# One-hot rows moved from VectorE to GpSimd, the copies of their sums from VectorE to ScalarE, in a small language-model tower

## The chip, the cores and the metric

One core of a Trainium2 chip runs the whole program, one launch. The metric is the device time in microseconds. Five engines work side by side, each through its own queue in order: TensorE (PE; its weight loads are shown apart as PEld), VectorE (DVE), ScalarE (ACT), GpSimd (POOL) and SyncE (SP, which issues most DMAs). They are ordered only by semaphores: an instruction can raise one when it ends, and an engine's queue can wait for a value.

## The reference

The input is a table of 32 rows of 128 token numbers below 16. A tower of two layers works on it with a model width of 128:

```python
h = _L0_tok_ref(x, emb_table, proj_w, proj_b)                 # 89 columns of embedding, 39 of a projected spectrum
h = h + _L0_attn_ref(_layernorm(h), q_w, kv_w)                # 8 heads, rows of the other half of the batch as keys
h = h + _L0_ffn_ref(_layernorm(h), ...)                       # top 64 of 512, top 128 of 256, top 64 of 512
h = h + _L1_attn_ref(_layernorm(h), Wq, Wk, Wv, Wg, bg, A, sink, v_null)   # gated cumulative queries, causal
h = h + _L1_ffn_ref(_layernorm(h), ...)                       # 16 experts, the best 2 of each token
```

The second attention needs, within each chunk of 64 positions, running sums over the positions (`jnp.cumsum(gi * qi)`).

## The kernel before

The first layer has no position in it, so rows of the same token and the same spectrum frame are equal. There are 48 kinds (`KINDS`, 3 frames by 16 tokens) in each of the 32 batch rows, and the first attention and the first feed-forward layer work on kinds: 1536 rows, 12 tiles of 128 (`NT`), tile `hd`. The second attention goes back to positions by matmuls with one-hot matrices.

Two families of one-hot tiles are made for that. `SPOTS` lists 10 pairs of a batch row (mod 8) and a tile of kinds that it touches, and for each there are 4 matrices of 128x128, one for each group of 8 batch rows. `spots` (line 265, GpSimd, in the first attention) says which kind stands at which position. `hot_l` is the same matrix turned: its partition is the position, its column the kind, made by comparing `row_no` (0 to 127 along the row) with `code_n` (a number for each position, line 282). `row_sums(n)` on TensorE multiplies 8 of these by `run_h`, a constant matrix of running sums, into PSUM banks 6 and 7; the result is copied to `sums` in SBUF, and banks 6 and 7 are used again for the next 8. `sums` is read only in the second attention.

The program is a row of blocks. At the end of a block all engines meet: each drains its queue, and none begins the next block before the last has come. The block of the first attention begins at line 217, that of the first feed-forward layer at line 648, that of the second attention at line 1198.

In the first attention GpSimd has little to do: it adds the frame to the tokens (line 269), takes a power for each of four groups (line 148), makes `spots`, then `code_n`, then five bf16 copies of constants (line 286).

The feed-forward layer goes through 12 units (`UNITS`): 4 groups of 3 tiles, each in 3 phases (the input patterns, the process weights, the output patterns). In each unit the largest entries of each row must be found. ScalarE and GpSimd approach a threshold together: `count(u, c)` on ScalarE counts in three tries (c = 0, 1, 2) how many entries lie above it (line 907, three activations with a sum), and `next_threshold` on GpSimd moves it by a chain of operations on 3 columns (lines 848 to 863). After two tries the threshold goes to VectorE (`thr`, line 889); after the third the number still missing is known (`last_ranks`). VectorE then marks what is below (`mark`, line 687), finds the entries nearest to the threshold and keeps the right ones (`take`: `top_marked` or `top_weights`), and tests whether anything was missed (`check`, line 776, through a matmul `flag` on TensorE). The kept entries are turned by TensorE, copied by ScalarE (`keptT_copy`, line 924), multiplied (line 1034) and put through the activation of the next phase (`proc_acts`, line 930), which gives the input of unit u+4. ScalarE works ahead: in the turn of unit u it counts for unit u+3 around its copies. VectorE takes in `largest(u+3)` the maximum of a process unit in the turn of unit u, just ahead of `check(u)`, so that `largest(4)` stands behind `mark(2)` and in front of `check(1)`. The orders in which each engine goes through the units are written out by hand.

The opening of this block is written out too. VectorE normalizes 4 groups of rows, then makes `hot_l` in 5 instructions of 8 matrices (line 812), then copies the 5 sums (line 816), each after its matmuls, and then begins `mark(0)`. TensorE transposes groups 0 and 1, multiplies them (`in_acts`, line 1002), forms two of the sums, goes on with group 2, forms the other three, and ends with group 3. ScalarE copies the transposed rows (`rowsT`, line 912), applies the activation (`in_acts`, line 917) and counts.

## Time and profile before

| | us |
|---|---|
| median of 3 runs (733.86 to 739.09) | 733.96 |
| the profiled execution | 734.88 |
| its span, first to last instruction | 733.0 |
| first attention ends, all engines meet | 116.5 |
| feed-forward layer ends, all engines meet | 303.4 |

All times of rows are counted from the span's start, in one profiled execution. The engines' busy times over the span are 514.5 us for TensorE, 396.5 for VectorE, 359.1 for ScalarE and 282.9 for GpSimd. A number behind "idle before" in a row is how long the engine had stood still, and after the arrow stands what released it; a name with a q (DVEq) is an engine's queue, which handles waits and branches.

### The profile page before, as it was taken

To read this page: it belongs to the slowest core of one execution; us is meant where nothing else is said; L and a number is where in the kernel's file an instruction comes from. 1 tells how busy PE (TensorE), PEld (TensorE's weight loads), DVE (VectorE), ACT (ScalarE), POOL (GpSimd) and SP (SyncE) were. 2 spreads that over 40 slices of the span, in tenths; PEclk is the share of its full clock that TensorE was granted. 3 is DMA by queue.
4 is the path that set the end of the run, shared out by engine and by line. 5 is a ranking of instruction groups with operands and counts; after the bars stand their busy time and mean duration, and the time that the engine had idled before them with its cause. 6 is when DMAs were issued, how large, how long until landed. Compare 5 with 4: busy or idle time off the path is not lost. (4 is left out here: it accounts for less than half of the span.)

```text
span 733.0 us, 13998 instructions
## 1 busy us (share of the span) xinstructions
PE 514.5 (70%) x3871; PEld 419.1 (57%) x3872; DVE 396.5 (54%) x1512; ACT 359.1 (49%) x1003; POOL 282.9 (39%) x461
## 2 busy tenths in 40 slices
PE   5678875548575766557788876721559999999950
PEld 1646673227453446444577765620159999999940
DVE  5225556489898879135467678563214344333415
ACT  3034433776999772333567665410034656465520
POOL 1522522453433331132012148575704445454540
PEclk9558987767986567766789998655759999999985
DMA  7400000000000000310000001113157777777319
GB/s 236 126 1 2 2 3 1 0 2 0 2 1 1 0 2 0 146 85 0 1 1 0 1 16 42 37 49 103 56 149 195 207 206 210 206 199 195 112 36 310
DMA packets 44144, 53.97 MB, mean 74 GB/s; under 512 B 9950, under 2 KB 28643, under 8 KB 43836
## 3 DMA queue, kind: packets, MB, share of 16 engines
q1 hardware_dynamic: 38332, 44.28, 21.3%
q0 software_dynamic: 4608, 8.54, 3.4%
q10 hardware_dynamic: 1152, 0.54, 0.2%
q8 instruction: 23, 0.38, 0.2%
q14 instruction: 29, 0.24, 0.1%
HBM read 41.56 MB, written 12.81 MB: 74 GB/s over the span
## 5 line engine op out<-in xcount | busy, mean ns | idle before, releaser
L1940 POOL DMA_INDIRECT ys_rows<-yo,dest x80 | 78.6, 983 | 101.1 <-POOLq L1937 88.2
L2021 ACT ACTIVATE hid<-acc,w1b 128x128 f32<-128x128 f32 x320 | 87.0, 382 | 57.6 <-ACTq L2018 57.5
L2073 PE MATMUL acc<-w_all,hid 128*128 x640 | 85.1, 281 | 1.9 <-issue 1.0
L2062 PE MATMUL acc<-xT,w1b 128*128 128x128 f32 x640 | 82.0, 284 | 1.8 <-PEq L2058 1.7
L2073 PEld LDWEIGHTS acc<-w_all,hid 128*128 128x128 f32 x640 | 77.5, 192 | 6.2 <-issue 4.2
L2062 PEld LDWEIGHTS acc<-xT,w1b 128*128 128x128 f32 x640 | 77.9, 199 | 3.2 <-issue 3.1
L1089 POOL DMA_INDIRECT xs_rows<-xr,posi x64 | 63.5, 992 | 27.6 <-issue 18.0
L907 ACT ACTIVATE signs<-act,neg_t 128x512 bf16<-128x512 f32 (+1 forms) x108 | 68.7, 640 | 8.1 <-POOL neg_t L849 4.1
L1895 DVE COPY xT<-acc 128x256 f32<-128x256 f32 x40 | 17.0, 425 | 82.6 <-DVEq L1894 82.6
L1026 PE MATMUL acc<-ident,kept 128*128 128x128 f32 x120 | 27.0, 407 | 29.4 <-DVEq L801 19.9
L1026 PEld LDWEIGHTS acc<-ident,kept 128*128 128x128 f32 x120 | 22.4, 212 | 30.6 <-DVEq L801 20.7
L2021 ACT ACT_TABLE_LOAD x6 | 7.7, 1283 | 61.5 <-ACTq L2018 61.5
L701 DVE MAX8 cand<-left 128x8 f32<-128x128 f32 x96 | 28.6, 378 | 7.3 <-issue 7.3
L148 POOL TENSOR_TENSOR rstd<-mv,cst 128x3 f32<-128x3 f32 x8 | 7.0, 870 | 64.3 <-POOLq L147 64.3
L1912 DVE TENSOR_TENSOR yo<-acc,share 128x256 f32<-128x256 f32 x40 | 17.0, 425 | 20.8 <-DVEq L1911 20.8
L2051 PE MATMUL acc<-ident,xg 128*128 128x128 f32 x80 | 16.2, 284 | 14.8 <-PEq L2050 14.8
L1034 PE MATMUL acc<-early_weights,keptT 128*128 128x256 f32 x96 | 23.9, 410 | 2.7 <-ACT keptT L924 2.7
L1686 PE MATMUL acc<-ident,rot 128*128 128x128 f32 x64 | 14.2, 394 | 15.0 <-DVE rot L1264 15.0
L924 ACT ACTIVATE keptT<-acc 128x512 f32<-128x512 f32 (+1 forms) x36 | 17.1, 515 | 14.5 <-PE acc L1026 14.5
L1676 PE MATMUL acc<-early_weights,spot_x 128*128 128x256 f32 x80 | 24.1, 402 | 0.0
L1454 POOL TENSOR_TENSOR sdq<-mvq,cst 128x4 f32<-128x4 f32 x8 | 8.1, 1015 | 40.1 <-DVE mvq L1273 40.1
L1034 PEld LDWEIGHTS acc<-early_weights,keptT 128*128 128x128 f32 x96 | 19.8, 211 | 6.2 <-ACT keptT L924 3.3
(323 smaller groups left out, 1251.4 us busy)
## 6 DMA issues: line engine op xcount, KB each, us to landing
w1b<-in_w1b SPq DMA_DIRECT2D x80, 258.0 KB
xg<-xs_rows SPq DMA_DIRECT2D x80, 66.0 KB
w_all<-in_w SPq DMA_DIRECT2D x1, 4096.0 KB, 12.3
w_all<-ys_rows SPq DMA_DIRECT2D x16, 256.0 KB, 6.0
code_r<-in_ids SPq DMA_DIRECT2D x1, 2048.0 KB, 8.1
out<-h SPq DMA_DIRECT2D x16, 128.0 KB, 3.7
ys_rows<-yo,dest POOLq DMA_INDIRECT x80
xs_rows<-xr,posi POOLq DMA_INDIRECT x64, 2.3
```

What stands on the lines that cost most here:

```text
L701: step(v.max(cand[:, b, s, 8 * q:8 * q + 8], left[:, b, s, :].rearrange("p (m q) -> p q m", q=SPLIT)[:, q, :]))
L907: m = A_(signs[:, u % 2, s, 0:n], a[:, s, :], ACT.Sign, bias=neg_t[:, u, s:s + 1], accum_out=above[:, u, s:s + 1])
L924: A_(keptT[:, u % 2, s, 0:n, :], banks(u)[:, s, 0:n * P].rearrange("p (c t) -> p c t", c=n), ACT.Copy).then_inc(s_kt, 1)
L1026: m = flip(banks(u)[:, s, c * P:(c + 1) * P], kept[:, u % 2, s, c * P:(c + 1) * P], ident[:, :])
L1034: m = mm(banks(u)[:, s, 0:N_PROC], keptT[:, u % 2, s, c, :], proc_w[:, c, :], start=(c == 0), stop=(c == 3))
L1089: nc.gpsimd.indirect_dma_start(xs_dram[:, :], bass.IndirectOffsetOnAxis(posi[:, q % RING, k, s:s + 1], 0), xr[:, q % RING, s, :], None).th ...
L1676: x = mm(kv_of(s), spot_x[:, n % 3, m, :], kvk[:, (3 * b + t) % AHEAD, :], start=(i == 0), stop=(i == len(parts) - 1))
L1895: v.tensor_copy(xT[:, G * m:G * m + G, :], flipped[:, 0:G * P].rearrange("p (s t) -> p s t", s=G)).then_inc(s_xg, 1)
L1940: nc.gpsimd.indirect_dma_start(ys_dram[:, :], bass.IndirectOffsetOnAxis(dest[:, m, n:n + 1], 0), yo[:, m, n, :], None, bounds_check=TOPK * ...
L2021: m = nc.scalar.activation(hid[:, at, c, :], acc[:, at, c * P:(c + 1) * P], ACT.Gelu, bias=w1b[:, n, FF + c:FF + c + 1])
L2062: t = nc.tensor.matmul(acc[:, at, c * P:(c + 1) * P], w1b[:, n, c * P:(c + 1) * P], xT[:, at, :], start=True, stop=True)
L2073: t = nc.tensor.matmul(acc[:, at, 0:P], hid[:, at, c, :], w2_all[:, bass.ds(row // REGION, 1), c, :].rearrange("p a c -> p (a c)"), start= ...
```

## The change

GpSimd makes `hot_l`, one 128x128 matrix in an instruction, 40 in all, behind its last work in the first attention. VectorE loses both the making of `hot_l` and the copies of the sums. ScalarE copies the sums: two ahead of the first `rowsT`, one behind it, one ahead of the third count of unit 0, and one ahead of the last `rowsT`. TensorE's `row_sums` move accordingly: two ahead of the first transposition, the others each behind one. `hot_l` and three semaphores are allocated further out, since they are now used in two blocks.

```diff
--- before.py
+++ after.py
@@ -64,6 +64,7 @@
 
         hd = sb("hd", [P, NT, C])
         spots = sb("spots", [P, 4 * len(SPOTS), P], bf16)
+        hot_l = sb("hot_l", [P, 4 * len(SPOTS), P], bf16)
         row_no = sb("row_no", [P, P])
         code_n = sb("code_n", [P, len(SPOTS), 4])
         run_h = sb("run_h", [P, P], bf16)
@@ -160,6 +161,7 @@
             return hd[:, bass.ds(t, 1), :].rearrange("p a c -> p (a c)")
 
 
+        s_sp, s_sc2, s_hl = sem("sums_psum"), sem("sums_ready"), sem("hot_rows_ready")
         early = ctx.enter_context(ExitStack())
 
         def early_sem(name):
@@ -286,6 +288,9 @@
                         g_.tensor_copy(half[:, :], full[:, :]).then_inc(s_pchain, 1)
                     pool.wait_ge(s_pchain, len(SPOTS) + 5)
                     pool.sem_inc(s_pchain, -(len(SPOTS) + 5))
+                    for n in range(len(SPOTS)):
+                        for g in range(4):
+                            g_.tensor_scalar(hot_l[:, 4 * n + g, :], row_no[:, :], code_n[:, n, g:g + 1], 0.0, ALU.is_equal, ALU.add).then_inc(s_hl, 1)
 
                 @block.vector
                 def _(dve):
@@ -577,16 +582,13 @@
                         if prep:
                             project_v(b) if odd else project_q(b, 1)
 
+
         sums = sb("sums", [P, 4 * len(SPOTS), P], bf16)
-        s_sp, s_sc2 = sem("sums_psum"), sem("sums_ready")
-        s_hl = sem("hot_rows_ready")
-
         with ExitStack() as ph:
             G = 3
             NGR = NT // G
             UNITS = 3 * NGR
             SPLIT = 4
-            hot_l = sb("hot_l", [P, 4 * len(SPOTS), P], bf16, ph)
             rows_n = sb("rows_n", [P, NT, C], f32, ph)
             rows_t = sb("rows_t", [P, NT, P], f32, ph)
             act1 = sb("act1", [P, NGR, G, N_IN], f32, ph)
@@ -808,13 +810,6 @@
                     stats_of(3)
                     rows_of(2)
                     rows_of(3)
-                    for n in range(0, len(SPOTS), 2):
-                        v.tensor_tensor(hot_l[:, 4 * n:4 * n + 8, :], code_n[:, n:n + 2, :].rearrange("p n g -> p (n g)").unsqueeze(2).to_broadcast([P, 8, P]),
-                                        row_no[:, :].unsqueeze(1).to_broadcast([P, 8, P]), ALU.is_equal).then_inc(s_hl, 1)
-                    for n in range(0, len(SPOTS), 2):
-                        dve.wait_ge(s_sp, n // 2 + 1)
-                        v.tensor_copy(sums[:, 4 * n:4 * n + 8, :].rearrange("p (a g) l -> p a g l", a=2),
-                                      acc[:, 6:8, :].rearrange("p a (g l) -> p a g l", g=4)).then_inc(s_sc2, 1)
                     mark(0)
                     take(0)
                     for u in range(UNITS):
@@ -907,6 +902,11 @@
                             m = A_(signs[:, u % 2, s, 0:n], a[:, s, :], ACT.Sign, bias=neg_t[:, u, s:s + 1], accum_out=above[:, u, s:s + 1])
                         m.then_inc(s_cnt, 1)
 
+                    def row_sums(n):
+                        act.wait_ge(s_sp, n // 2 + 1)
+                        A_(sums[:, 4 * n:4 * n + 8, :].rearrange("p (a g) l -> p a g l", a=2),
+                           acc[:, 6:8, :].rearrange("p a (g l) -> p a g l", g=4), ACT.Copy).then_inc(s_sc2, 1)
+
                     def rowsT(g):
                         act.wait_ge(s_fxp, g + 1)
                         A_(rows_t[:, G * g:G * g + G, :], banks(g)[:, :, 0:P], ACT.Copy).then_inc(s_fxt, 1)
@@ -954,17 +954,22 @@
                             act.wait_ge(s_hd, g - 1)
                         A_(ffn_out[:, g % 2, :, :], banks(u)[:, :, 0:P], ACT.Copy).then_inc(s_oc, 1)
 
+                    row_sums(0)
+                    row_sums(2)
                     rowsT(0)
+                    row_sums(4)
                     rowsT(1)
                     in_acts(0)
                     count(0, 0)
                     in_acts(1)
                     count(0, 1)
                     rowsT(2)
+                    row_sums(6)
                     count(0, 2)
                     count(1, 0)
                     in_acts(2)
                     count(1, 1)
+                    row_sums(8)
                     rowsT(3)
                     count(1, 2)
                     count(2, 0)
@@ -1002,7 +1007,7 @@
                             mm(banks(g)[:, s, :], rows_t[:, G * g + s, :], in_pat[:, :], start=True, stop=True).then_inc(s_psum, 1)
 
                     def row_sums(n):
-                        pe.wait_ge(s_hl, n // 2 + 1)
+                        pe.wait_ge(s_hl, 4 * n + 8)
                         if n:
                             pe.wait_ge(s_sc2, n // 2)
                         for g in range(8):
@@ -1053,16 +1058,17 @@
                                 m = mm(banks(u)[:, s, 0:P], keptT[:, u % 2, s, c, :], out_pat[:, c, :], start=(c == 0), stop=(c == 3))
                         m.then_inc(s_op, 1)
 
+                    row_sums(0)
+                    row_sums(2)
                     rowsT(0)
+                    row_sums(4)
                     rowsT(1)
                     in_acts(0)
                     in_acts(1)
-                    row_sums(0)
-                    row_sums(2)
                     rowsT(2)
+                    row_sums(6)
                     in_acts(2)
-                    for n in range(4, len(SPOTS), 2):
-                        row_sums(n)
+                    row_sums(8)
                     rowsT(3)
                     in_acts(3)
                     for u in range(UNITS):
```

## Rows read from the trace of the kernel before

**Rows 1.** The page's first line.
```profile
span 733.0 us, 13998 instructions
```
**Rows 2.** Busy time by stretch: stretch, length; busy (and instructions) of each engine; clock; DMA.
```profile
171.00:245.00 74.00, 48.70 (x212) 36.39 (x209) 66.23 (x293) 64.42 (x189) 27.79 (x112) 0.75 0.00 1
```
**Rows 3.** Timeline of VectorE in the opening: start, duration, instruction, idle before.
```profile
125.62 5.76 DVE L812 TENSOR_TENSOR hot_l<-code_n,row_no 128x1024 bf16<-128x1024 f32 x5
...
148.84 2.07 DVE L687 SCALAR_TENSOR_TENSOR left<-act,thr 128x512 f32<-128x512 f32 x3
...
169.95 2.07 DVE L687 SCALAR_TENSOR_TENSOR left<-act,thr 128x512 f32<-128x512 f32 x3
171.93 0.95 DVE L692 TENSOR_REDUCE nmax<-act 128x3 f32<-128x768 f32 x1
```
**Rows 4.** Timeline of ScalarE in the opening.
```profile
131.84 0.72 ACT L907 ACTIVATE signs<-act,neg_t 128x512 bf16<-128x512 f32 x1 [4.12 <-POOL neg_t L849]
...
138.86 0.72 ACT L907 ACTIVATE signs<-act,neg_t 128x512 bf16<-128x512 f32 x1 [0.59 <-POOL neg_t L863]
...
148.03 0.49 ACT L912 ACTIVATE rows_t<-acc 128x384 f32<-128x384 f32 x1 [1.00 <-PE acc L996]
...
158.63 0.72 ACT L907 ACTIVATE signs<-act,neg_t 128x512 bf16<-128x512 f32 x1 [2.05 <-POOL neg_t L863]
...
163.30 0.60 ACT L924 ACTIVATE keptT<-acc 128x512 f32<-128x512 f32 x1 [0.33 <-PE acc L1026]
...
170.91 0.38 ACT L930 ACTIVATE act<-acc 128x256 f32<-128x256 f32 x1 [1.25 <-PE acc L1034]
```
**Rows 5.** Groups of instructions, 117 to 150 us: busy, mean ns, idle before.
```profile
L816 DVE CAST sums<-acc 128x1024 bf16<-128x1024 f32 x5 | 6.1, 1224 | 11.5 <-PE acc L1009 11.5
```
**Rows 6.** Timeline of GpSimd in the opening of the feed-forward layer.
```profile
127.81 3.63 POOL L848 TENSOR_SCALAR neg_t<-total 128x3 f32<-128x3 f32 x1 [3.11 <-ACT act L917]
131.52 0.29 POOL L849 TENSOR_SCALAR neg_t<-neg_t 128x3 f32<-128x3 f32 x1
...
138.91 0.20 POOL L889 TENSOR_SCALAR thr<-neg_t 128x3 f32<-128x3 f32 x1
```
**Rows 7.** Timeline of GpSimd late in the first attention.
```profile
81.61 11.87 POOL L265 TENSOR_SCALAR spots<-code_r,spot_row 128x512 bf16<-128x512 int32 x6
93.67 2.31 POOL L282 TENSOR_SCALAR code_n<-code_c 128x4 f32<-128x4 f32 x10 [0.19 <-POOLq L279]
96.06 0.29 POOL L286 CAST run_h<-run_sum 128x128 bf16<-128x128 f32 x1
...
97.00 0.29 POOL L286 CAST ones_h<-ones 128x128 bf16<-128x128 f32 x1
```
**Rows 8.** Line 217, the engines' meeting: duration in ns, first and last start.
```profile
L217 POOLq DRAIN  x1: 41/41/41, 97.4 to 97.4; - x1
...
L217 DVEq DRAIN  x1: 10/10/10, 116.4 to 116.4; - x1
...
L217 DVEq EVENT_SEMAPHORE  x1: 21/21/21, 116.5 to 116.5; - x1
```
**Rows 9.** Groups of instructions of GpSimd over the whole span, by shape.
```profile
L265 POOL TENSOR_SCALAR spots<-code_r,spot_row 128x512 bf16<-128x512 int32 x10 | 19.9, 2002 | 0.0
...
L282 POOL TENSOR_SCALAR code_n<-code_c 128x4 f32<-128x4 f32 x10 | 1.8, 196 | 0.7 <-POOLq L279 0.2
```
**Rows 10.** Timeline of TensorE and ScalarE in the opening.
```profile
120.11 0.90 PE L996 MATMUL acc<-ident,rows_n 128*128 128x128 f32 x3 [4.46 <-DVE rows_n L675]
...
121.04 0.49 ACT L912 ACTIVATE rows_t<-acc 128x384 f32<-128x384 f32 x1 [9.63 <-PE acc L996]
...
132.66 1.01 PE L1009 MATMUL acc<-run_h,hot_l 128*128 128x128 bf16 x8 [2.64 <-DVE sums L816]
...
164.76 6.11 PE L1034 MATMUL acc<-early_weights,keptT 128*128 128x256 f32 x24
```
**Rows 11.** Line 848: shortest, median and longest of its instructions in ns.
```profile
L848 POOL TENSOR_SCALAR neg_t<-total x12: 192/194/3629, 127.8 to 261.7; 128x3 f32<-128x3 f32 x12
```

## The prediction

> **What bounds the kernel now.** The change touches two stages of a program of 733.0 us [rows 1]: the first attention (up to 116.5 us) and the feed-forward layer behind it (to 303.4 us). I looked first at the totals of the layer's middle: VectorE is busy 66.23 of 74 us and ScalarE 64.42 [rows 2], so neither alone can be called the bound, and the order of the two has to be followed. VectorE's timeline shows what it does before it begins a unit's search: it finishes the normed rows, makes 5 blocks of one-hot rows (125.62 to 131.38), copies their sums out of PSUM, and starts `mark(0)` at 148.84 and `mark(2)` at 169.95, with `largest(4)` (line 692) behind it at 171.93 [rows 3]. From 148.84 on it has hardly a gap. ScalarE's timeline shows how the other side stands: it waits 4.12 us for the first threshold, 0.59 for the third count of unit 0, 1.00 for a transposition, 2.05 for the last threshold of unit 2, and its last `proc_acts(0)` runs at 170.91, to 171.29 [rows 4]. `largest(4)` needs just that result, 0.64 us before VectorE comes to it. So at this point the two chains are level: an earlier VectorE is worth no more than what ScalarE's chain gains too.
>
> **What leaves VectorE.** Five blocks of one-hot rows, 5.76 us [rows 3], and five copies of 1.22 us with 11.5 us of waiting in front of them [rows 5]. `mark(0)` then waits only for its threshold. That one was ready at 138.91 + 0.20 [rows 6], 9.7 us before it was used.
>
> **The one-hot rows on GpSimd.** Instead of 5 instructions of 8 rows there are 40 of 128x128, put behind GpSimd's last work in the first attention. That work ends at 97.29 [rows 7]. The block of the program ends with all engines meeting: GpSimd arrives at 97.4 and waits, VectorE at 116.4, and all are let go at 116.5 [rows 8]. So 40 instructions are free if they fit between 97.5 (0.2 us for the wait on the earlier ones, as ahead of line 282 [rows 7]) and 116.4: 18.9/40 = 0.47 us each. Beyond that every one lengthens the block, because nothing in the feed-forward layer starts before the meeting. VectorE and ScalarE do their attention work beside them; the 128x512 one-hots of line 265 already ran beside the same work.
>
> The trace has no 128x128 one-hot on GpSimd. The low bound is a plain conversion of a 128x128 tile (line 286): 0.24 us from start to start [rows 7], 40 x 0.24 = 9.6 us, end at 107, no cost. The high bound is line 265: the same pair of operations with the same kind of pointer operand and bf16 output, on 512 elements, 11.87 us for six [rows 7], 2.0 each; with the 0.196 us that a 4-element instruction takes [rows 9] that is (2.0 - 0.196)/508 = 3.55 ns an element, and 0.196 + 124 x 3.55 ns = 0.64 us, 25.4 us in all, end at 122.9: 6.4 us late. A quarter of the row, 0.50 us, gives 20 us and 1.1 us late. I take 0.60, near the upper end, because line 265 is the nearest row in everything but its input type (int32 instead of f32) and its length: 24 us, end at 121.5, the meeting 5.1 us later.
>
> The Trainium skill (GPSIMD Engine Reference, 4.1 Engine selection) says that one-input elementwise work on GpSimd "is roughly line-rate". The conversion row agrees with it (0.24 us), line 265 does not (2.0 us for 512 elements). By that rule the 40 instructions would cost nothing; that is the first rival below. On the other side the skill (GPSIMD: programming the Q7 cores, SBUF Data Layout) says that with conversion every element goes through float32 on the read port, whatever its type; by that int32 is no excuse for line 265, and the lateness would be the 5 us that I take.
>
> **The copies on ScalarE.** Its copies out of PSUM take 0.49 us for 384 columns and 0.60 for 512 [rows 4]: 0.86 ns a column, so 1.04 us for 1024; the upper end is VectorE's 1.22 [rows 5], the lower 0.95 if part is overlapped. The first three pairs lie in the opening, where ScalarE waits 9.63 us for the first rows and TensorE 4.46 [rows 10]: two rounds of eight matmuls (1.01 at the slow end [rows 10]) and a copy take about 4 us, from 116.6 to 120.7, and the first transposition is over at 121.0. The margin is 0.3 us; I take 0, with 0 to 0.5 for the range. TensorE's wait for each copy stands in front of `rowsT` in its queue, so a late copy would hold the transpositions up. The third copy fits between the two `rowsT` (121.5 and 123.4).
>
> The fourth copy, `row_sums(6)`, stands in front of count(0,2). ScalarE waited 0.59 us there for the threshold [rows 4], so 1.04 costs about 0.4. The fifth, `row_sums(8)`, falls where it waited 1.00 us for a transposition queued behind the sums on TensorE; that wait goes, since the sums are no longer held by VectorE: cost 0.
>
> **What the opening gains.** GpSimd's first threshold step (line 848, three elements) starts at 127.81 and takes 3.63 us, to 131.44, the moment when VectorE's one-hots end; the median of its twelve runs is 194 ns [rows 3, 6, 11]. Without VectorE's blocks it should take 0.19, and count(0,0) starts at 128.4 instead of 131.84: 3.4 us. Down ScalarE's chain:
> count(0,2): 3.4 - 0.4 = 3.0 earlier, and `mark(0)` starts at about 135.6, 13.2 us earlier.
> count(2,2): the wait of 2.05 us was on GpSimd while VectorE was in `kept`; VectorE is now elsewhere, and I estimate that 1.0 of it is left: 4.0 earlier, at 154.6.
> `keptT_copy(0)`: VectorE's selection is long done, so 0.33 us [rows 4] and the like between its three copies go. The first copy ends at 159.4, TensorE's 24 matmuls for `proc_acts(0)` take 6.1 us more [rows 10], and its last activation ends at 165.9 instead of 171.29: 5.4 earlier.
> `largest(4)` waits there: VectorE, up to 13 us ahead till then, gives back all but 6. From here the loop runs as before, shifted by the smaller of the two, some 5.5 us. The bounds are 3.0 (only the first term reaches the end) and 6.5. Nothing behind the layer depends on a fixed time, so the shift reaches the end.
>
> The allocation of `hot_l` and of three semaphores further out moves no work. Sum: -5.5 + 5.1 = -0.4 us. The profiled execution took 734.88 us, 1.9 outside its span, so it becomes 734.5; the median of the runs, 733.96, becomes 733.5.
>
> **Rivals.** (1) A one-hot of 128 columns is cheap, at most 0.47 us. For it: the conversion row. Against it: line 265. The meeting stays at 116.5 and the time is 734.0 - 5.5 = 728.5. (2) VectorE alone bounds the layer, and its 13.2 us at `mark(0)` come through: 734.0 - 13.2 + 5.1 = 725.9, or 720.8 with cheap one-hots. Against it stands `largest(4)`, which was reached just after its input. (3) Slower than before: VectorE's marks and `kept` steps now lie beside GpSimd's threshold steps, where before VectorE sat waiting for sums. One such VectorE step takes 0.7 us (a third of the 2.07 [rows 3]), and line 848 shows a GpSimd step held until VectorE's ended. Five thresholds of units 1 and 2 meet them; at 0.8 us each, 4.0 of the gain go, 1.5 is left, and with one-hots at the upper bound the time is 734.0 - 1.5 + 6.4 = 738.9. It decides from the point where the opening gains less than the meeting loses. (4) The change doesn't do what it says: line 848 is slow for a reason of its own. Then 2.1 is left of the gain and the time is 734.0 - 2.1 + 5.1 = 737.0.
>
> **How the numbers follow.** Forecast, one-hots at 0.55 to 0.65 us: 0.50, at 733.5, and with the 0.50-us row in between (729.6) another 0.12. Rival 1: 0.20. Rival 2: 0.05. Rival 3: 0.08. Rival 4: 0.05. About 1% (7.3 us) is what a measurement of this kernel can tell from no change. Below 726.6 lie rival 2 and a small part of rival 1: 0.07. Above 741.3 lies the tail of rival 3: 0.05. The rest, 0.88, is within. The range goes from rival 1 with 6.5 us of gain, 727.5, to 3.0 of gain with 6.4 lost and half a us of late copies, 738.0.
>
> **What would show it.** The new one-hots on GpSimd: 40 instructions at 0.60 us, the last ending near 121.5, and the meeting right behind it; at 0.47 or less I am wrong in the main term. Line 848 at 0.2 us; the start of count(0,0) 11.9 us behind the meeting, instead of 15.3; `mark(0)` 19 us behind it; `largest(4)` waiting for ScalarE. A `largest(4)` that waits for nothing, or more than 6 us gained from the meeting to the end of the layer, would speak for rival 2; GpSimd steps of 0.7 us in units 0 to 2 for rival 3.

## The result, and the profile after

The changed kernel took 742.0 us (median of 20 runs, 738.8 to 746.0) against 733.8 for the kernel before (20 runs, 730.8 to 740.0). The ratio is 1.0104, 95% interval 1.0079 to 1.0128: slower by 1%, outside the predicted range. Single executions of either kernel lie at two levels of TensorE's mean granted clock, and a comparison has to keep them apart. Ten of the changed kernel's 20 executions took 738.8 to 740.5 us at 0.799 or 0.800, the other ten 743.5 to 746.0 at 0.782 to 0.785; none lies between, so the median of 742.0 is the middle of a gap. On the one chip where the clocks of both kernels are on record, that of h3 below, the changed kernel took 739.4 and 740.2 at 0.799 and 0.792, and 744.6 to 745.8 at 0.780 to 0.785 (four of six executions); the kernel before took 731.1 to 735.4 at 0.790 to 0.798 (nine of eleven), and 740.2 and 742.3 at 0.783 and 0.781. So the loss is about 7 us at the higher level; at the lower one, where the kernel before has only two executions, it is about 4.

The profiled execution of after took 738.79 us, at a mean granted clock of 0.800; that of before 734.88, at 0.788. The last column is a second profile of the changed kernel (h3 below, an execution of 744.86 us).

| us | before | after | after, second profile |
|---|---|---|---|
| first attention, to the meeting of the engines | 116.5 | 126.0 | 125.7 |
| feed-forward layer | 186.9 | 183.1 | 185.5 |
| second attention | 196.5 | 196.2 | 198.6 |
| rest | 233.1 | 231.7 | 233.0 |
| span | 733.0 | 737.0 | 742.8 |
| mean granted clock of TensorE | 0.788 | 0.800 | 0.782 |

The new instructions of GpSimd in the profile after (duration shortest/median/longest in ns, first and last start), and its timeline row:

```profile
L293 POOL TENSOR_SCALAR hot_l<-row_no,code_n x40: 714/715/723, 98.0 to 125.0; 128x128 bf16<-128x128 f32 x40
```
```profile
98.04 27.69 POOL L293 TENSOR_SCALAR hot_l<-row_no,code_n 128x128 bf16<-128x128 f32 x40 [0.21 <-POOLq L290]
```

40 instructions in 27.69 us are 0.69 us each. The end is at 125.7, and the meeting right behind it. Line 219 of after, which answers to line 217 in [rows 8], and VectorE's first instruction behind it:

```profile
L219 DVEq DRAIN  x1: 10/10/10, 114.7 to 114.7; - x1
...
L219 POOLq DRAIN  x1: 8324/8324/8324, 117.5 to 117.5; - x1
...
L219 DVEq EVENT_SEMAPHORE  x1: 21/21/21, 126.0 to 126.0; - x1
```
```profile
126.08 0.68 DVE L136 BATCH_NORM_STATS2 stats<-hd 128x6 f32<-128x128 f32 x3 [11.68 <-PEq L219]
```

In before GpSimd arrived 19 us ahead of VectorE; now VectorE has been ready since 114.7 and stands still for 11.68 us. (That VectorE came at 114.7 and not at 116.4 is no merit of the change: the eight versions below in which GpSimd is done in time met at 114.5 to 115.8. Against those the changed kernel's meeting is 10.2 to 11.5 us late; against the profile of before it is 9.5.)

Behind the meeting, the steps of the opening: GpSimd's first threshold step (line 843, in before 848), VectorE's `mark` and `largest(4)`, ScalarE's copies, TensorE's process matmuls for `proc_acts(0)`.

```profile
137.00 0.20 POOL L843 TENSOR_SCALAR neg_t<-total 128x3 f32<-128x3 f32 x1 [2.87 <-ACT act L917]
```
```profile
137.60 0.72 ACT L902 ACTIVATE signs<-act,neg_t 128x512 bf16<-128x512 f32 x1 [0.69 <-POOL neg_t L844]
...
168.43 1.53 ACT L924 ACTIVATE keptT<-acc 128x512 f32<-128x512 f32 x3
...
171.63 0.72 ACT L902 ACTIVATE signs<-act,neg_t 128x512 bf16<-128x512 f32 x1 [1.67 <-POOL neg_t L855]
...
177.58 0.38 ACT L930 ACTIVATE act<-acc 128x256 f32<-128x256 f32 x1 [1.25 <-PE acc L1039]
```
```profile
144.91 2.08 DVE L689 SCALAR_TENSOR_TENSOR left<-act,thr 128x512 f32<-128x512 f32 x3 [9.76 <-POOL thr L884]
...
178.09 0.95 DVE L694 TENSOR_REDUCE nmax<-act 128x3 f32<-128x768 f32 x1 [7.09 <-ACT act L930]
```
```profile
169.06 8.49 PE L1039 MATMUL acc<-early_weights,keptT 128*128 128x256 f32 x24 [6.89 <-ACT keptT L924]
```
```profile
L907 ACT ACTIVATE sums<-acc x5: 1012/1023/1026, 127.1 to 152.9; 128x1024 bf16<-128x1024 f32 x5
```

Line 843 takes 0.20 us where line 848 took 3.63 [rows 6]; count(0,0) starts 11.6 us behind the meeting (15.3 in before); `mark(0)` starts 18.9 behind it (32.3 in before); the copies take 1.02 us each. `largest(4)` waits 7.09 us for ScalarE's `proc_acts(0)`, and that for TensorE, whose 24 matmuls take 8.49 us where they took 6.11 [rows 10]. The windows say why (stretch, length, busy us and instructions of PE, PEld, DVE, ACT and POOL, granted clock, DMA share, GB/s):

```profile
143.00:150.00 7.00, 5.32 (x17) 2.43 (x17) 5.06 (x14) 7.00 (x19) 4.79 (x18) 0.76 0.01 2
150.00:166.00 16.00, 6.29 (x24) 3.13 (x24) 11.93 (x60) 14.27 (x41) 7.57 (x27) 0.86 0.00 1
166.00:175.00 9.00, 5.94 (x14) 4.78 (x15) 4.97 (x16) 6.55 (x19) 5.39 (x14) 0.50 0.00 1
```

TensorE had stood still for 6.89 us, and from 166 to 175 us its granted clock is 0.50, the 1.2 GHz level. A handy point to compare kernels by is VectorE's reading of a unit's flag (the cast of `missed_i`), counted from the meeting. These are the rows for units 1 and 6 in before, and for unit 1 in after:

```profile
172.99 0.14 DVE L776 CAST missed_i<-acc 1x1 int32<-1x1 f32 x1
...
233.76 0.15 DVE L776 CAST missed_i<-acc 1x1 int32<-1x1 f32 x1 [0.24 <-PE acc L1015]
```
```profile
179.16 0.14 DVE L778 CAST missed_i<-acc 1x1 int32<-1x1 f32 x1
```

For unit 1 it comes at 56.5 in before and at 53.2 in after, 3.3 us earlier.

### The profile page after: what moved, and what is told of

Its sections match the earlier page's. It is cut to its first block and busy times, and to the rows that moved or that the text cites. A ratio compares the mean times of both kernels' runs of the same rounds, so it can differ in the third digit from the quotient of the medians.

```text
span 737.0 us, 14033 instructions
## 1 busy us (share of the span) xinstructions
PE 510.4 (69%) x3871; PEld 416.0 (56%) x3872; DVE 385.6 (52%) x1502; ACT 363.8 (49%) x1008; POOL 309.7 (42%) x501
## 5 line engine op out<-in xcount | busy, mean ns | idle before, releaser
L1031 PE MATMUL acc<-ident,kept 128*128 128x128 f32 x120 | 24.6, 379 | 29.7 <-DVEq L803 19.5
L1031 PEld LDWEIGHTS acc<-ident,kept 128*128 128x128 f32 x120 | 20.3, 197 | 31.0 <-DVEq L803 20.3
L293 POOL TENSOR_SCALAR hot_l<-row_no,code_n 128x128 bf16<-128x128 f32 x40 | 27.7, 715 | 0.2 <-POOLq L290 0.2
```

The costliest lines, as they stand in the source:

```text
L293: g_.tensor_scalar(hot_l[:, 4 * n + g, :], row_no[:, :], code_n[:, n, g:g + 1], 0.0, ALU.is_equal, ALU.add).then_inc(s_hl, 1)
L1031: m = flip(banks(u)[:, s, c * P:(c + 1) * P], kept[:, u % 2, s, c * P:(c + 1) * P], ident[:, :])
```

## The experiments

Times that follow "unit 1's flag" are counted from each kernel's own meeting. "e2 against before" and the like are ratios with their 95% intervals. Unless said otherwise an edit is made to the changed kernel.

**e1, prices.** The kernel before, with probes behind GpSimd's last work in the first attention, into a tile that nobody reads.

```diff
+for q in range(4): g_.tensor_scalar(hot_x[:, q, :], row_no[:, :], code_n[:, 0, q:q + 1], 0.0, ALU.is_equal, ALU.add)
+# then: mult for is_equal; a constant for the pointer, with is_equal and with mult;
+# 512 columns of f32 and of int32; 128 columns of int32
```

> The kernel before with probes behind GpSimd's last work in the first attention, into a tile that nothing reads: one-hots of 128 columns from f32 with a pointer operand (as in the change), the same with multiply and add instead of the comparison, both with immediates, one-hots of 512 columns from f32, of 512 and of 128 columns from int32. If the length-and-slope reading of line 265 holds (2.0 us for 512), the f32 one-hot of 128 columns stays near 0.69 us from start to start as in the changed kernel, the multiply one near 0.24 and the int32 one near 0.64. If the pointer operand is what costs, the immediate form is near 0.24. If a fixed cost was left out, 512 columns of f32 take about 2.0 and 128 take 0.69, so that the fixed part is 0.25 and the slope 3.4 ns. The time stays within 3 us of the kernel before.

```profile
96.62 2.80 POOL L292 TENSOR_SCALAR hot_x<-row_no,code_n 128x128 bf16<-128x128 f32 x4 [0.21 <-POOLq L290]
99.40 1.41 POOL L294 TENSOR_SCALAR hot_x<-row_no,code_n 128x128 bf16<-128x128 f32 x4
100.79 2.58 POOL L296 TENSOR_SCALAR hot_x<-row_no 128x128 bf16<-128x128 f32 x4
103.34 1.08 POOL L298 TENSOR_SCALAR hot_x<-row_no 128x128 bf16<-128x128 f32 x4
104.40 3.97 POOL L300 TENSOR_SCALAR hot_x<-row_no,code_n 128x512 bf16<-128x512 f32 x2
108.35 3.97 POOL L302 TENSOR_SCALAR hot_x<-code_r,spot_row 128x512 bf16<-128x512 int32 x2
112.29 2.79 POOL L304 TENSOR_SCALAR hot_x<-code_r,spot_row 128x128 bf16<-128x128 int32 x4
```

The time was 734.55 us (one execution), so probes that end ahead of VectorE's last work cost nothing that shows. From the start of one row to the start of the next, an instruction takes 0.69 to 0.70 us as a one-hot, 0.35 with mult in place of the comparison, 0.64 with a constant in place of the pointer, 0.27 with both. The comparison about doubles the price; the type of the input does not enter (3.97 for two of 512 columns in f32 and in int32, 2.80 and 2.79 for four of 128). This fits the Trainium skill (GPSIMD: programming the Q7 cores, SBUF Data Layout), by which, with conversion, every element goes through float32 even where it is float32 already. From 512 and 128 columns, (1.985 - 0.695)/384 = 3.36 ns a column and 0.265 us of fixed cost: of the expectation's three readings the third holds. The Trainium skill's rule that one-input elementwise work is roughly line-rate (GPSIMD Engine Reference, 4.1 Engine selection) stands there beside add, multiply and max. The multiplication by a constant, 0.27 us, lies near the conversion's 0.24 that the prediction set beside that rule; the comparison, 0.64 to 0.70, does not.

**e2, the lateness alone.** The kernel before, with 40 more one-hots of GpSimd in the same place, into a tile that nobody reads. All that the layer does is left as it was.

```diff
+for n in range(len(SPOTS)):
+    for g in range(4):
+        g_.tensor_scalar(hot_x[:, 4 * n + g, :], row_no[:, :], code_n[:, n, g:g + 1], 0.0, ALU.is_equal, ALU.add)
```

> The kernel before, untouched, with 40 extra one-hots on GpSimd behind its last work in the first attention, into a tile that nothing reads; VectorE still makes the real ones. If the late meeting is the whole loss, the meeting moves to about 126 (9.5 us later) and the feed-forward layer keeps its 186.9 us: 743 to 744. If the pause of the other engines at the meeting slows TensorE's clock so much that the layer suffers too, the layer is over 2 us longer and the time is 746 or more.

746.6 us (744.1 to 749.5, 4 runs), e2 against before 1.0135 [1.0085, 1.0185]: 9.9 us. In the profiled execution, the one of 749.5, the meeting is at 124.9, 8.4 later than in before, and nothing of that is made up behind it. VectorE's one-hots are back in the opening here, and so is the long threshold step, though at another place of the timeline:

```profile
137.35 2.46 POOL L853 TENSOR_SCALAR neg_t<-total 128x3 f32<-128x3 f32 x1 [4.28 <-ACT act L922]
```

But the 9.9 us are not the lateness alone. In this profile the layer, with the same work, is 192.6 us long against before's 186.9: VectorE waits 4.00 us at unit 6's flag (0.24 in before), and the six 512-column matmuls that stand ahead of that flag on TensorE take 5.48 us (3.29 in before), in a stretch in which the granted clock is 0.50.

```profile
247.86 0.15 DVE L781 CAST missed_i<-acc 1x1 int32<-1x1 f32 x1 [4.00 <-PE acc L1020]
```
```profile
227.00:243.00 16.00, 10.42 (x31) 5.58 (x30) 13.19 (x65) 13.67 (x36) 3.95 (x18) 0.50 0.01 2
```

That is the sign which the expectation gave to its second reading, a layer over 2 us longer and 746 or more. That the standstill at the meeting lowers the clock there is not shown by it: e3 and e4, which meet at 114.9 and 114.8, wait the same 4.00 us.

**e3, the gain alone.** VectorE makes the one-hots in its waits of the first attention, in 5 instructions; GpSimd makes none. The copies and the orders are those of the change.

```diff
-for n ...: for g ...: g_.tensor_scalar(hot_l[...], row_no, code_n, 0.0, ALU.is_equal, ALU.add)
+# VectorE, in the last three steps of the first attention:
+if k == STEPS0 - 2: one_hots(0); one_hots(2)
+if k == STEPS0 - 1: one_hots(4); one_hots(6)
+if k == STEPS0: one_hots(8)
```

> The changed kernel, but the one-hot rows are made by VectorE in its own waits of the first attention (4 blocks of 8 ahead of its additions in steps 6 and 7, one ahead of its weighing in step 8). If the price of the GpSimd one-hots is the whole loss, the meeting is back at 116 to 117, the layer takes about 183 us, as in the changed kernel, and the time is 729 to 731. If the copies on ScalarE and TensorE's new order lose what the opening gains, it is 733 or more.

732.8 us (725.1 to 737.8, 12 runs), e3 against before 0.9946 [0.9909, 0.9982], 4.0 us faster. The meeting is at 114.9, so VectorE's 5.9 us of one-hots found room in its waits. Unit 1's flag comes at 52.0. So the change without its late meeting is no slower than before: the loss comes from the lateness. As sizes of the two halves the figures are rough. +9.9 (e2, 6.2 to 13.6) and -4.0 (e3, -6.7 to -1.3) are together +5.9; the change measured +7.6 (1.0104 of 733.8), inside the interval that the two leave. But e2's layer is longer in its profile, as shown above, and most of e3's gain lies in two of its executions: 725.1 and 725.2 at mean granted clocks of 0.807 and 0.809, against 730.3 to 737.8 for the other ten, at 0.781 to 0.789.

And the layer of e3's profile is 187.0 us long, where about 183 was expected: no shorter than before's 186.9. (Its meeting is 1.6 us earlier than before's, no more than in f2 and g2 below, whose first attention is that of before.) The 4.5 us that unit 1's flag is earlier are lost at unit 6's, which in before came at 117.3 and comes at 117.3 here:

```profile
232.21 0.15 DVE L791 CAST missed_i<-acc 1x1 int32<-1x1 f32 x1 [4.00 <-PE acc L1033]
```
```profile
216.26 0.29 PE L1033 MATMUL acc<-missed,ones 128*1 128x1 f32 x6
...
226.47 5.48 PE L1064 MATMUL acc<-early_weights,aggT 64*128 64x512 f32 x6
231.89 0.29 PE L1033 MATMUL acc<-missed,ones 128*1 128x1 f32 x6
```
```profile
211.00:227.00 16.00, 10.42 (x31) 5.92 (x32) 14.18 (x72) 13.65 (x37) 3.92 (x18) 0.50 0.01 2
227.00:243.00 16.00, 12.40 (x34) 6.38 (x33) 10.94 (x50) 11.87 (x33) 5.02 (x21) 0.50 0.00 0
```

The flag is a small matmul (line 1033) that stands in TensorE's queue behind the previous unit's six 512-column matmuls (line 1064, the end of `out_in`, which is TensorE's work in units 4 to 7). At a granted clock of 0.50 these take 5.48 us; the same six take 3.41 in the profile after, where the granted clock is 0.61 in that stretch, and no flag of units 1 to 6 is waited for:

```profile
235.49 3.41 PE L1051 MATMUL acc<-early_weights,aggT 64*128 64x512 f32 x6
...
227.00:243.00 16.00, 9.52 (x36) 6.22 (x36) 13.94 (x65) 15.68 (x42) 5.51 (x24) 0.61 0.01 2
```

**e4, the one-hots divided.** GpSimd makes 24 of the matrices, VectorE the last 16 in the opening, in two instructions.

```diff
-for n in range(len(SPOTS)):
+for n in range(6):
     ...g_.tensor_scalar(hot_l...)
+for n in (6, 8): v.tensor_tensor(hot_l[:, 4 * n:4 * n + 8, :], code_n..., row_no..., ALU.is_equal)
```

> The changed kernel, but GpSimd makes only 24 of the 40 one-hot matrices (16.6 us at 0.69, which ends at about 114.6, ahead of the meeting) and VectorE the other 16 in two blocks behind its normed rows in the opening. If only what stands out beyond the meeting costs, the meeting is at 116 to 117, the layer takes 183 to 184 us and the time is 730 to 731.5. If GpSimd's one-hots also slow VectorE in the attention, the meeting is later than 117.

732.3 us (10 runs), 0.9966 [0.9933, 0.9999]. GpSimd's part ends at 114.5, just in time, and the meeting is at 114.8:

```profile
97.84 16.67 POOL L293 TENSOR_SCALAR hot_l<-row_no,code_n 128x128 bf16<-128x128 f32 x24 [0.21 <-POOLq L290]
```

16 one-hots fewer on GpSimd turn the loss into a small gain, if any (the interval ends at 0.9999): 24 fit, 40 don't. VectorE's attention work was not slowed beside them, which was the expectation's other reading. What went is the lateness; the layer of this profile is 187.0 us long as in e3, not 183 to 184, with the same 4.00 us of waiting at unit 6's flag.

**f1, f2, f3, matmuls without use.** 20 bf16 matmuls behind each flag, to keep TensorE's clock up: in the changed kernel (f1), in the kernel before (f2), in e3's kernel (f3).

```diff
 for u in range(UNITS):
     flag(u)
+    for w in range(20): mm(bank[7][:, 0:P], run_h[:, :], run_h[:, :], start=True, stop=True)
```

> The changed kernel with 20 matmuls of 128x128 bf16 into an unused PSUM bank behind each flag of the feed-forward layer, where TensorE waits some 3 us for VectorE's answer; their results are not read. If what the opening gains is given back by TensorE running at 1.2 GHz in the process units, so that VectorE waits 4 us for the flag of unit 6, that wait goes in all executions: 739 or less, with little spread, and a granted clock above 0.80. If the clock has no part in it, the time stays at 742 or rises by the extra matmuls.

> The kernel before with the same 20 matmuls behind each flag. If the clock theory holds, the executions of 735 to 741 go, and it gains 2 to 5 us over the kernel before: 729 to 732. The rival, that TensorE's extra work costs what it saves, gives 734 or more.

> One-hots made by VectorE in its waits of the first attention, copies on ScalarE, and the same 20 matmuls behind each flag. If the gain of the opening (4.5 us at the check of unit 1) is lost only to the clock, it comes through here: 4 to 6 us below the kernel before with the same matmuls, 724 to 727. If it is lost to ScalarE's order or to the waits of the process units whatever the clock, it is within 2 us of the kernel before with these matmuls.

f1: 742.5 us, 1.0128 [1.0057, 1.0199]; still two levels (738.3 and 738.4; 746.5 and 749.1), with 4.01 us of waiting at unit 6's flag in its profile. f2: 735.8, 1.0033 [0.9977, 1.0089], no gain, with the same 4.01 us in its profile. f3: 729.1 (725.4 to 729.9, 6 runs), 0.9927 [0.9883, 0.9971], the fastest version found; it is 6.6 us below f2, but above the 724 to 727 that was expected, and its interval overlaps e3's [0.9909, 0.9982], so a gain from the matmuls is not clear of the noise. In f3's profile the granted clock from 227 to 243 us is 0.91, the wait at unit 6's flag is 1.36, and the layer is 180.7 us long:

```profile
227.00:243.00 16.00, 11.55 (x83) 7.20 (x81) 12.19 (x54) 14.79 (x42) 5.78 (x24) 0.91 0.00 0
```

In this profile, with the clock up in that stretch, the opening's gain reaches the end of the layer. The six matmuls of line 1064 ahead of unit 6's flag take 2.84 us here, and still 5.49 in f1 and f2: the matmuls without use don't put the clock up everywhere, and f1 and f2 missed.

**f4 and g4, the copies left on VectorE.** As e3, but the copies of the sums and the orders of ScalarE and TensorE are those of before; g4 has the matmuls without use as well.

```diff
+for n in range(0, len(SPOTS), 2):  # VectorE, ahead of mark(0)
+    dve.wait_ge(s_sp, n // 2 + 1)
+    v.tensor_copy(sums..., acc[:, 6:8, :]...)
-row_sums(0) ... row_sums(8)  # ScalarE
```

> One-hots made by VectorE in its waits of the first attention, but the copies stay on VectorE and TensorE and ScalarE keep their orders of before. The first threshold step of GpSimd is then free of VectorE's one-hots (3.4 us earlier), and VectorE starts its first mark when its fifth copy is done. If the copies' move to ScalarE is worth nothing, the check of unit 1 is as early as with the copies on ScalarE (52 us behind the meeting); if it is worth something, it lies between 52 and 56.5.

> VectorE makes the one-hot rows in its waits of the first attention and copies the sums in the opening as before; TensorE runs 20 matmuls without use behind each flag. Theory (the opening's gain needs only the one-hots' move; the matmuls without use hold the granted clock up in the process units, as they did with the copies on ScalarE, where the median was 729.1): 727 to 730. Rival (the matmuls without use stand in TensorE's way and it was the copies on ScalarE that made that version faster): 731 to 734.

f4: 730.9 us (4 runs), 0.9965 [0.9913, 1.0018]; unit 1's flag at 53.1. Of the 4.5 us that e3 gains there, 3.4 come from the one-hots' leaving and 1.1 from the copies'. In this profile the wait at unit 6's flag is 0.27 us and the layer 183.6 us long, so 3.3 us of the opening's gain reach its end with no matmuls added. g4: 732.9 (12 runs), 0.9979 [0.9948, 1.0009], where 727 to 730 was expected; the useless matmuls did not help here (the six matmuls ahead of unit 6's flag took 5.48 us, against 3.31 in f4, and the wait was 2.38).

**g1, the one-hots alone.** GpSimd's 40 one-hots, with the copies and orders of before.

```diff
+for n ...: for g ...: g_.tensor_scalar(hot_l...)  # GpSimd, as in the change
 # copies, row_sums: as before
```

> The change without its second half: GpSimd makes the one-hot rows in the first attention, VectorE goes on copying the sums in the opening, and the orders of ScalarE and TensorE are those of before. Theory (40 one-hots at 0.69 us end behind VectorE's last work; nearly all of what the opening gains comes from the 5.76 us of one-hots that leave VectorE): the meeting at 125.9 us as in the changed kernel; unit 1's threshold check (the cast of missed) 53 to 54 us behind it, against 56.5 in the kernel before and 53.2 in the changed kernel; the layer 183 to 185 us long in an execution with the granted clock of TensorE at 0.79 to 0.80; 739 to 743 in all. Rival (it is the copies' move to ScalarE that frees VectorE and makes the gain): the check stays at 55 to 56.5 us, and the time is 742 to 744.

746.7 us (4 runs), 1.0157 [1.0093, 1.0221], more than was expected. The meeting is at 127.1, and unit 1's flag at 55.6 instead of 53 to 54: with the same work in the layer as f4 it is 2.5 us later. TensorE's first 12 matmuls of the layer take 7.82 us against 6.64 in f4, at a granted clock of 0.50 in the ten us behind the meeting (0.66 in f4). The first row is f4's, the others are g1's:

```profile
120.82 6.64 PE L1019 MATMUL acc<-early_weights,rows_t 128*128 128x512 f32 x12
```
```profile
133.75 7.82 PE L1006 MATMUL acc<-early_weights,rows_t 128*128 128x512 f32 x12
```
```profile
127.00:137.00 10.00, 4.86 (x10) 2.54 (x11) 7.89 (x40) 2.95 (x5) 3.47 (x4) 0.50 0.01 2
```

The layer of this profile is 189.7 us long. The flag lies where the expectation's rival put it (55 to 56.5), but neither side holds cleanly: the gain of the one-hots' leaving is there in f4, without the copies' move, and nearly gone here.

**h1, h2, the standstill.** The idea was that the late meeting costs twice, since TensorE stands still for 12 to 14 us around it and then begins at 1.2 GHz. So it gets matmuls without use up to the meeting, in g1's kernel (h1) and in the changed kernel (h2).

```diff
+for q in range(22, 4 * len(SPOTS) + 1):  # TensorE, behind its last work of the first attention
+    pe.wait_ge(s_hl, q)
+    for w in range(6): nc.tensor.matmul(bank[7][:, 0:P], run_h[:, :], run_h[:, :], start=True, stop=True)
```

> The kernel with GpSimd's one-hot rows and VectorE's copies, and TensorE with 6 bf16 matmuls without use behind each of GpSimd's last 19 one-hots, so that it stands still in front of the meeting for under 1 us instead of 12. Theory (the late meeting costs twice: 10 us of waiting, and then a TensorE that begins the layer's opening at 1.2 GHz because it stood still; the granted clock was 0.50 in the first 10 us behind the meeting, and 0.66 in the kernel whose meeting was at 114.5): in_acts(0), line 1006, 12 matmuls, in 6.0 to 6.7 us instead of 7.82; unit 1's check 53 to 54 us behind the meeting instead of 55.6. Rival (the meeting's lateness has nothing to do with it): in_acts in 7.8 us, the check at 55 to 56 us.

> The changed kernel with the same matmuls without use in front of the meeting. Theory: the opening runs at a higher granted clock, and unit 1's check comes 52 to 52.8 us behind the meeting instead of 53.2; 737 to 741 us in all, and if TensorE's standstill is also what puts half of the changed kernel's executions on the lower mean clock, nine of ten executions lie below 741. Rival (the standstill of TensorE in front of proc_in(0), 6.9 us long, decides and is still there; the lower level comes from elsewhere): proc_in(0) takes 8.4 to 8.5 us, the check stays at 53 us, and executions of 743 to 746 are as frequent as in the changed kernel.

```profile
114.00:126.00 12.00, 8.75 (x104) 5.74 (x102) 0.00 (x0) 0.00 (x0) 11.32 (x17) 1.00 0.00 1
126.00:136.00 10.00, 4.87 (x10) 2.54 (x11) 7.89 (x40) 2.96 (x5) 3.46 (x4) 0.54 0.01 2
```

These are h1's windows: the granted clock is 1.00 up to the meeting and 0.54 behind it all the same. (Between the meeting and its first transposition TensorE stands still again, 3.76 us; but so it does in f4, 4.45 us, at 0.66.) The first 12 matmuls take 7.49 us, where 6.0 to 6.7 was expected, unit 1's flag comes at 55.1, and the time is 745.8 us (4 runs), 1.0139 [1.0082, 1.0196]. h2: flag at 53.5 where 52 to 52.8 was expected, 745.8 us, 1.0163 [1.0125, 1.0202], all six executions between 744.4 and 747.3; its process matmuls took 7.46 us, neither the 8.4 of the rival nor the 6.11 of before, and close to the 7.30 of the second profile of the unedited kernel (h3). The theory of the standstill ahead of the meeting falls.

**h3, the changed kernel once more**, with no edit.

> The changed kernel once more, on the same chip as the two above. Both theories: 738.5 to 746.5 us, some executions at a mean granted clock of 0.80 and some at 0.78. Should the profiled one be of the lower level, the theory that the output units' matmuls take back the opening's gain there expects a wait for TensorE's flag of about 4 us at the check of unit 6, with the six output matmuls of line 1051 at 5.5 us; the rival (the low level costs its 5 us in the second attention) expects 1 to 2 us there.

744.7 us, 1.0127 [1.0081, 1.0172]; four of six executions at the lower level, the profiled one among them (second profile in the table). Against the first profile its layer is 2.4 us longer, its second attention 2.4 and the rest 1.3. At unit 6's flag VectorE waits 1.36 us, not 4, and the process matmuls for `proc_acts(0)` take 7.30 us, not 8.49:

```profile
169.71 7.30 PE L1039 MATMUL acc<-early_weights,keptT 128*128 128x256 f32 x24 [6.19 <-ACT keptT L924]
```
```profile
241.46 0.15 DVE L778 CAST missed_i<-acc 1x1 int32<-1x1 f32 x1 [1.36 <-PE acc L1020]
```

So the lower level isn't paid at one place: the wait is what the expectation's rival gave, but of the 5.8 us between these two profiles the second attention has only 2.4. In the layer, unit 1's flag still comes 3.6 us earlier than in before (52.9), but unit 6's only 1.5 (115.8), and VectorE waits for TensorE there and at unit 5's flag (0.69).

**g2, g3, half of the process matmuls.** 12 of each 24, in the kernel before (g2) and in the changed one (g3).

```diff
-for c in range(4):
-    m = mm(banks(u)[:, s, 0:N_PROC], keptT..., start=(c == 0), stop=(c == 3))
+for c in range(2):
+    m = mm(banks(u)[:, s, 0:N_PROC], keptT..., start=(c == 0), stop=(c == 1))
```

> The kernel before with 12 of the 24 process matmuls of each unit left out (the output is no longer that of the reference). Theory (in the process units TensorE at 1.2 GHz is what holds the checks of units 6 to 8 up): those waits for TensorE's flag, 0.24, 1.83 and 2.24 us in the profile of before, go, and the layer is 3 to 5 us shorter: 728 to 731 in all. Rival (the waits come from the flag's place behind turn and not from the matmuls' length): the checks of units 6 to 8 wait as before, and the time stays within 1 us of 733.

> The changed kernel with 12 of the 24 process matmuls of each unit left out (the output is no longer that of the reference). Theory (what the opening gains, 4.5 us at unit 1's check, reaches the end of the layer unless TensorE at 1.2 GHz takes it back in the process units; the meeting stays 9.5 us late): no 4-us wait at unit 6's check in any execution, the opening's 12 matmuls instead of 24 end earlier, the layer is 4 to 7 us shorter than that of the kernel before with the same cut, and the whole is 3 to 5.5 us longer than that kernel in executions of the same granted clock. Rival (the gain is lost in the layer for another reason, such as ScalarE or VectorE being the bound of the later units): the layer is as long as that of the cut kernel before, and the whole is 8 to 10 us longer.

771.6 and 776.2 us: the totals say nothing, since with other sums the thresholds fail in a later unit and VectorE takes its long search (24 times over 512 entries, between the flags at 260.1 and 308.4 us in g2):

```profile
L783 DVE MAX8 top<-left 128x8 f32<-128x512 f32 x24 | 15.0, 682 | 3.2 <-DVEq L789 2.9 <-DVEq L127 0.2
```

The expectation also put the waits wrongly. Those at the flags of units 6 to 8 were to go and are there in g2 (1.05, 1.89 and 2.29 us): these flags stand behind the matmuls of units 5 to 7, which are those of `out_in`, and only those of `proc_in`, the process matmuls of units 0 to 3, were cut. What can be read is the stretch before that. Unit 1's flag: 56.7 in g2 against 56.5 in before, 50.1 in g3 against 53.2 in after. Shorter process matmuls give the kernel before nothing, and the changed kernel 3.1 us; there the 12 take 5.49 us where the 24 took 8.49:

```profile
168.18 5.49 PE L1039 MATMUL acc<-early_weights,keptT 128*128 128x256 f32 x12 [6.89 <-ACT keptT L924]
```

So of the two it is the changed kernel in which TensorE's process matmuls stand at the end of the opening's chain.

## Why the prediction was wrong

The prediction was 733.5 us, range 727.5 to 738.0; the result is 742.0. The step that failed is the price in "The one-hot rows on GpSimd": 0.60 us for each was taken and 0.69 measured, so that the meeting came 9.5 us later instead of 5.1. Beside it the gain in "What the opening gains" was put too high: 5.5 us, of which the layer shows 3.8 in the first profile and 1.4 in the second.

**The one-hot.** "I take 0.60, near the upper end"; 0.64 was to be the upper bound. Measured: 0.69 from start to start, 27.7 us for the 40 where 24 were predicted. The row it was taken from, line 265 [rows 7], was the right one, and e1 shows that the difference named there, int32 for f32, is none. The error is in the line through two points: the second point, 0.196 us for 4 elements [rows 9], is an add and a multiplication with constants, and e1 finds that a comparison costs about twice as much as a multiplication of the same size. The fixed part of a comparison with a pointer is 0.265 us, so the shorter instruction costs 0.69 where the line gave 0.64. Then 0.60 was taken, below the line, without a row for it. That is 3.7 us, and the start was 0.5 later than assumed (98.04 against 97.5). The meeting came 9.5 us later and not 5.1. At 0.69 the prediction's own sum, with its gain of 5.5, is 734.9 + 9.5 - 5.5 = 738.9 for a profiled execution; the profile is 738.79. The agreement is luck: the layer gained 3.8 and not 5.5, and the stages behind it, which the sum left as they were, came out 1.7 us shorter. In the second profile the same terms are 9.2 late, 1.4 gained and 2.0 lost behind the layer.

**The opening.** The mechanism was as predicted at nearly each step (11.6 us to count(0,0), predicted 11.9; 18.9 to `mark(0)`, predicted 19; copies 1.02, predicted 1.04; count(2,2) 3.9 us earlier relative to the meeting, predicted 4.0; no waits between the three copies of `keptT`; `largest(4)` waits for ScalarE). The last term was mis-sized: "TensorE's 24 matmuls for `proc_acts(0)` take 6.1 us more" was read off a row of a stretch with another granted clock, 0.84 in before:

```profile
164.00:171.00 7.00, 7.00 (x35) 5.90 (x33) 6.93 (x35) 4.23 (x13) 2.05 (x4) 0.84 0.00 0
```

They took 8.49 us at 0.50, 2.4 more (7.30 in the second profile), so `proc_acts(0)` ended 2.8 us earlier and not 5.4. g3 shows that this term lies on the chain. The layer became 3.8 us shorter in the first profile, inside the bounds of 3.0 to 6.5, and 1.4 in the second, below them.

**The rest of the layer.** "From here the loop runs as before, shifted": not so when TensorE is at 1.2 GHz in the matmuls of `out_in` (units 4 to 7). Then VectorE, earlier than before, meets a flag that isn't earlier, and the gain is gone (e3: 4.00 us) or partly gone (the changed kernel's second profile: 0.69 and 1.36 us, and of 3.6 us at unit 1 only 1.5 are left at unit 6). In its first profile there is no such wait.

**From the profile to the median.** The prediction took the median to lie 0.9 us below the profiled execution. In the changed kernel the profiled execution was one of the higher level, and the median lies 3.2 above it.

**The rivals.** Cheap one-hots (1): no, 0.69 against the break-even of 0.47. VectorE alone as the bound (2): no, it waits 7.09 us at `largest(4)`. Threshold steps held up beside VectorE's marks and `kept` steps (3): yes, but small. Ahead of count(1,2) two of GpSimd's steps take 0.70 and 0.73 us, and ScalarE, which did not wait for GpSimd there in before, waits 0.74 us; from there it runs without a gap to count(2,1), whose result count(2,2) waits for, so this is on the chain to `proc_acts(0)`. It is 0.74 us where the rival needed 4.0. Later six steps take 0.52 to 0.80 us and ScalarE waits 1.67 us for them, but its next waits are for TensorE (1.25 us ahead of the last `proc_acts(0)`), so nothing of that reached the end. This rival's 738.9 is near the profiled time, for another reason. Line 848 slow for a reason of its own (4): no; it is short wherever VectorE's one-hots are gone from its side (0.20 in after, f4 and g1), and long where they are back (2.46 in e2).

```profile
153.15 0.70 POOL L853 TENSOR_TENSOR move<-above,gain 128x3 f32<-128x3 f32 x1 [3.09 <-ACT signs L902]
153.93 0.73 POOL L857 TENSOR_TENSOR neg_t<-base_t,move 128x3 f32<-128x3 f32 x1
...
166.56 0.52 POOL L864 TENSOR_SCALAR rest<-above 128x3 f32<-128x3 f32 x1 [1.11 <-ACT signs L902]
167.17 0.80 POOL L865 TENSOR_TENSOR spare<-rank_no,rest 128x48 f32<-128x48 f32 x1
...
170.42 0.64 POOL L851 TENSOR_TENSOR base_t<-neg_t,short 128x3 f32<-128x3 f32 x1
```

```profile
155.03 0.72 ACT L902 ACTIVATE signs<-act,neg_t 128x512 bf16<-128x512 f32 x1 [0.74 <-POOL neg_t L858]
```

These are from the timelines of GpSimd and ScalarE in after; elsewhere in the opening the steps of lines 851, 853 and 857 take 0.19 to 0.20 us.

**What stays open.** Which level of TensorE's clock an execution takes. The change doesn't decide it alone: both kernels show both, with the changed kernel on the lower one more often (four of six against two of eleven on the same chip, and ten of the 20 of the result). The late meeting isn't it either: e3, whose meeting is at 114.9, ran ten of its twelve executions at 0.781 to 0.789, and its two at 0.807 and 0.809 took 725.1 and 725.2. Matmuls without use behind the flags left three versions of four no faster than the same version without them, and in the fourth (f3) the difference is not clear of the noise. A busy TensorE ahead of the meeting did not keep the clock up behind it in h1 (0.54), and in h2, where it was higher (0.69 from 126 to 136 us, against 0.59 in after), the time was no shorter.

## What to carry to other kernels

Price a new instruction from a row with the same operation, not only with the same tile: on GpSimd a comparison cost about twice a multiplication, and a line through two different operations gave too low a price. Work put "for free" in front of a meeting of all engines has a hard edge: 24 such instructions cost nothing, and from there on each is paid in full by every engine, so divide it (e4), or give it to an engine that waits there anyway (e3). A gain that depends on TensorE's next result is only as good as the granted clock of the stretch in which that result is made; read it from the stretch, not from the mean.

## What was not expected of the hardware

GpSimd's `tensor_scalar` on 128x128: 0.27 us for a multiplication by a constant, 0.35 by a pointer, 0.64 for a comparison with a constant, 0.69 to 0.70 with a pointer; 3.36 ns for each further column of a comparison. TensorE's granted clock was 1.00 in 12 us of useless matmuls and 0.54 in the 10 us behind them (h1). And single executions of one kernel on one chip lie 5 us apart at mean granted clocks of 0.80 and 0.78.
